# A recommendation model on one core: dots of two samples in one matmul, and the front in another order

### What is the reference?

```python
x = numerical_input                                   # [1024, 13]
for w, b in bot_params:                               # 13 -> 512 -> 256 -> 128
    x = jax.nn.relu(x @ w.T + b)
bottom = x
emb = jax.vmap(lambda tbl, idx: tbl[idx])(emb_tables, categorical_inputs.T)   # 26 tables
concat = jnp.concatenate([bottom[:, None, :], jnp.transpose(emb, (1, 0, 2))], axis=1)
inter = jnp.einsum('bnd,bmd->bnm', concat, concat)    # 27 x 27 dots of each sample
ti, tj = jnp.tril_indices(NUM_TABLES + 1, -1)
inter_flat = inter[:, ti, tj]                         # 351 pairs
y = jnp.concatenate([bottom, inter_flat, pad], axis=1)
for w, b in top_params[:-1]:                          # 480 -> 1024 -> 1024 -> 512 -> 256
    y = jax.nn.relu(y @ w.T + b)
w, b = top_params[-1]
return y @ w.T + b                                    # -> 1
```

### Which lines change?

The dots take two samples in one matmul: the stationary operand is 64 columns of `vT` (two samples, each padded from 27 to 32 slots), the moving one 52 columns (26 features of each of the two), and two column tiles of 64 stand in place of four of 32. Half of each result, the products of two different samples, is not read. A half of 64 samples now fills both banks of `dots` and not one, so the dots of a half wait for the copies of the half just before it. The ring of gathered rows is counted in single rows, 23 in all, with 8 semaphores for landings. In the front, the plans are in another order: the turns and dots of tile 0 stand further ahead among the blocks of the bottom network, and tile 1's first turn comes later. Of the first 8 loads of weights the high part is first rounded by ScalarE into PSUM, from where VectorE takes the low part, and ScalarE takes most of the copies that make the high parts; ScalarE has every third block of the bottom network and not every second. Three of the six moves of a half go through ScalarE's DMA queue in three of the 16 halves. Three matmuls on zeros and one activation stand at the start.

```diff
--- before.py
+++ after.py
@@ -26,13 +26,17 @@
 TURNS = (4, 3, 3, 3)
 TURN0 = tuple(sum(TURNS[:q]) for q in range(4))
 TURN_GROUPS = 2 * len(TURNS) * TILES
-RING = 6
-SLOT = TABLES + 1
+FETCHES = COLS * 2 * TILES
+RING = 23
+LANDINGS = 8
+SLOT = 32
+FEATURES = TABLES + 1
 
 QUAD = 4
-QROWS = HALF // QUAD
+TWOS = HALF // 2 // QUAD
 SMALL = 14
 ONES_ROW = 95
 PAD_ROW = 127
@@ -77,8 +81,19 @@
 BOT_ORDER = bottom_order()
 
-VIA = 0
+VIA = 8
 STAGED = 512
+HIGH_ON_DVE = (13, 15)
+BOT_ON_ACT = [j for j in range(len(BOT_ORDER)) if j % 3 == 0]
+BOT_ON_DVE = [j for j in range(len(BOT_ORDER)) if j % 3 != 0]
+SPLIT_MOVES = ((0, 1), (1, 1), (7, 1))
+WARM = 3
 
@@ -114,20 +129,20 @@
 BIAS_COLS = 1792
 
 PE_PLAN = """
-    bbbbbbbbbbbbbTbbTbbbTbbTbTbTbbdTbbTbTdbTmmmTfmTmmmfdTmTmTmmTfmmfdTTmmmfTTfmmmdmmfTTyfmmfmmmTmmmT
...
+    bbbbbbbbbbbTbbbbbTTbTbbbbdTbTbbTbTbdbbmmTmTmfTfmmTmTdmmmTmfmTTfdmmTTmmTffmmmTmfmmfyTdmTmfmmmmTmf
...
     mfmmyfmmfmmmmmmfmmfmmmffmmfy
 """
 ACT_PLAN = """
-    rrrrhrrbbsrrvhrrvrhvreeerebvhreeeevbshHsvhHeeevebhvHHehveeebsHvHeeeeRbvyHsHvHeHeeebsHvHvRysHveee
...
+    rrhwwrhwrwbbshrwwrvhwvwhrwweeervehrwhvwwbhweeMeerwswhhbvhsHHhvheeeebvHvhHeeeMvebhsHHvRsHyeeveHeb
...
 """
 DVE_PLAN = """
-    rrhlrrlrshrlvrrlrvhrlvrlreveeerhllveeeerhlslcvholcsloevhelvcleeochloevleeechclovosceeecevocsovcv
...
+    rrrrllrrlrvlrsrllrvrlrlrlrleveerrvellrleereellslllcvclovoslveleehcleocvloehelvececloosvcccsoveee
...
 """
 
@@ -154,13 +169,13 @@
         w_lo = sb("w_lo", [P, W_COLS], F32R)
         bottom = sb("bottom", [P, B], F32)
         ident = sb("ident", [P, P], F32)
-        ident_r = sb("ident_r", [P, P], F32R)
         vec = sb("vec", [P, sum(VECS)], F32)
         bias4 = sb("bias4", [P, 1], F32)
         bias = sb("bias", [P, BIAS_COLS], F32)
         rows_of = sb("rows_of", [P, TILES * TABLES], I32)
-        gathered = sb("gathered", [P, RING * max(TURNS), D], F32)
+        gathered = sb("gathered", [P, RING, D], F32)
         vT = sb("vT", [P, P, SLOT], F32)
+        vT_flat = vT[:].rearrange("p s m -> p (s m)")
         pairs = sb("pairs", [P, 2, 2, 3, HALF], F32)
         dots_j = sb("dots_j", [SMALL, SMALL, HALF], F32)
         y = sb("y", [P, TILES], F32)
...
...
@@ -230,11 +246,19 @@
 
         def rows_landed(G):
 
-            return 16 * sum(TURNS[g % 4] for g in range(G % RING, G + 1, RING))
+            return rows_in[G % LANDINGS], 16 * TURNS[G % 4] * (G // LANDINGS + 1)
+        def first_fetch(G):
+            return COLS * (G // 4) + TURN0[G % 4]
+        def group_of(fetch):
+            return next(G for G in range(TURN_GROUPS) if fetch < first_fetch(G) + TURNS[G % 4])
 
         def bottom_read(j):
 
-            return (bottom_dve if j % 2 else bottom_act), j // 2 + 1
+            if j in BOT_ON_ACT:
+                return bottom_act, BOT_ON_ACT.index(j) + 1
+            return bottom_dve, BOT_ON_DVE.index(j) + 1
 
         def bottom_of(t):
 
@@ -252,7 +276,9 @@
 
         def weights_whole(n):
 
-            return (w_hi_act if n % 2 else w_hi_dve), n // 2 + 1
+            if n in HIGH_ON_DVE:
+                return w_hi_dve, HIGH_ON_DVE.index(n) + 1
+            return w_hi_act, n + 1 - sum(m < n for m in HIGH_ON_DVE)
 
         def bank(t, i):
 
@@ -263,6 +289,17 @@
 
         def layer_out(n):
             return (s_h1, s_h2, s_h2)[n]
+        def move_rows(queue, t, h, r):
+            at, j = 32 * r + big_rows(r), small_first(r) - 1
+            queue.dma_start(pairs[at:at + small_rows(r), t % 2, h].rearrange("p c b -> p (c b)"),
+                            dots_j[0:small_rows(r), j:j + 3].rearrange("p j b -> p (j b)")
+                            ).then_inc(pairs_in[h], 16)
+        def move_first(queue, t, h):
+            queue.dma_start(pairs[31:32, t % 2, h, 0:2].rearrange("p c b -> p (c b)"),
+                            dots_j[0:1, 0:2].rearrange("p j b -> p (j b)")).then_inc(pairs_in[h], 16)
+            queue.dma_start(pairs[63:64, t % 2, h, 1], dots_j[1:2, 1]).then_inc(pairs_in[h], 16)
 
         block = ctx.enter_context(nc.Block())
 
@@ -289,22 +326,14 @@
             sp.dma_start(bias[:], biases.to_broadcast([P, BIAS_COLS])).then_inc(bias_in, 16)
             sp.dma_start(bias4[:], last_bias.to_broadcast([P, 1])).then_inc(bias_in, 16)
 
-            def move_pairs(t, h):
-                d = t % 2
+            for t, h in HALVES:
                 sp.wait_ge(small_act, 2 * t + h + 1)
                 sp.wait_ge(small_dve, 2 * t + h + 1)
-                for r in reversed(range(4)):
-                    at = 32 * r + big_rows(r)
-                    j = small_first(r) - 1
-                    sp.dma_start(pairs[at:at + small_rows(r), d, h].rearrange("p c b -> p (c b)"),
-                                 dots_j[0:small_rows(r), j:j + 3].rearrange("p j b -> p (j b)")
-                                 ).then_inc(pairs_in[h], 16)
-                sp.dma_start(pairs[31:32, d, h, 0:2].rearrange("p c b -> p (c b)"),
-                             dots_j[0:1, 0:2].rearrange("p j b -> p (j b)")).then_inc(pairs_in[h], 16)
-                sp.dma_start(pairs[63:64, d, h, 1], dots_j[1:2, 1]).then_inc(pairs_in[h], 16)
-            for t, h in HALVES:
-                move_pairs(t, h)
+                for r in (3, 2, 1):
+                    move_rows(sp, t, h, r)
+                if (t, h) not in SPLIT_MOVES:
+                    move_rows(sp, t, h, 0)
+                    move_first(sp, t, h)
             sp.wait_ge(y_done, TILES)
             sp.dma_start(out.rearrange("(p t) o -> p (t o)", p=P), y[:]).then_inc(y_out, 16)
             sp.wait_ge(y_out, 16)
@@ -321,16 +350,18 @@
             nc.gpsimd.affine_select(out=ident[:], in_=ident[:], compare_op=ALU.not_equal, fill=1.0, base=0,
                                     pattern=[[-1, P]], channel_multiplier=1).then_inc(ident_done, 1)
             pool.wait_ge(idx_steps, 4)
+            freed = 0
             for G in range(TURN_GROUPS):
-                if G >= RING:
-                    pool.wait_ge(turn_done, G - RING + 1)
-                    pool.sem_inc(part_free, 1)
                 for e in range(TURNS[G % 4]):
-                    c = COLS * (G // 4) + TURN0[G % 4] + e
+                    c = first_fetch(G) + e
+                    if c >= RING and group_of(c - RING) >= freed:
+                        freed = group_of(c - RING) + 1
+                        pool.wait_ge(turn_done, freed)
+                        pool.sem_inc(part_free, 1)
                     nc.gpsimd.indirect_dma_start(
-                        gathered[:, max(TURNS) * (G % RING) + e, :], None, tables,
+                        gathered[:, c % RING, :], None, tables,
                         bass.IndirectOffsetOnAxis(ap=rows_of[:, c:c + 1], axis=0)
-                    ).then_inc(rows_in[G % RING], 16)
+                    ).then_inc(rows_landed(G)[0], 16)
 
         @block.tensor
         def _(pe):
@@ -357,39 +388,33 @@
                 last.then_inc(bottom_done, 1)
 
             def turn(G):
-                pe.wait_ge(rows_in[G % RING], rows_landed(G))
+                pe.wait_ge(*rows_landed(G))
                 if G == 0:
                     pe.wait_ge(ident_done, 1)
                 if G >= 2:
                     pe.wait_ge(vT_act if G % 2 else vT_dve, G // 2)
                 for e in range(TURNS[G % 4]):
                     last = nc.tensor.transpose(turned[:, G % 2, e * P:(e + 1) * P],
-                                               gathered[:, max(TURNS) * (G % RING) + e, :], ident[:])
+                                               gathered[:, (first_fetch(G) + e) % RING, :], ident[:])
                 last.then_inc(turn_done, 1)
 
             def dot(t, h):
                 pe.wait_ge(vT_dve, 4 * t + 2 * h + 2)
                 pe.wait_ge(vT_act, 4 * t + 2 * h + 2)
                 pe.wait_ge(vT_bottom, 2 * t + h + 1)
-                if t > 0:
-                    pe.wait_ge(big_act, 2 * t + h - 1)
-                    pe.wait_ge(big_dve, 2 * t + h - 1)
-                for a in range(QROWS):
-                    for q in range(QUAD):
-                        s = HALF * h + QROWS * q + a
-                        last = nc.tensor.matmul(dots[32 * q:32 * q + SLOT, h, a * TABLES:(a + 1) * TABLES],
-                                                vT[:, s, :], vT[:, s, 1:SLOT], start=True, stop=True,
-                                                tile_position=(0, 32 * q))
+                if 2 * t + h > 0:
+                    pe.wait_ge(big_act, 2 * t + h)
+                    pe.wait_ge(big_dve, 2 * t + h)
+                else:
+                    pe.wait_ge(pads_set, 1)
+                for u in range(2):
+                    for a in range(TWOS):
+                        for q in range(2):
+                            s = HALF * h + HALF // 2 * u + 2 * (TWOS * q + a)
+                            last = nc.tensor.matmul(dots[64 * q:64 * q + 64, u, 2 * a * TABLES:2 * (a + 1) * TABLES],
```

(87 more changed lines are left out.)

### What does the profiler show before the change?

One profiled execution on the slowest core, in us unless ns is written; L12 is line 12 of the kernel. 1 busy time (PEld: TensorE's weight loads), 2 busy tenths in 40 slices (PEclk: granted clock), 3 DMA queues, 4 the chain that ended last, 5 costly groups with the idle time before them and its releaser, 6 DMA issues.

```text
span 342.2 us, 8795 instructions
## 1 busy us (share of the span) xinstructions
PE 311.1 (91%) x3632; PEld 258.2 (75%) x3632; DVE 181.7 (53%) x359; ACT 128.8 (38%) x311; POOL 207.3 (61%) x216
## 2 busy tenths in 40 slices
PE   4999863998889997999989998999999999978995
PEld 2667652887778896888868897889888988877884
DVE  3367676669847273353647274637664553352132
ACT  2225544253626062252437053526462352141011
POOL 5777777777777777777677777777777710000000
PEclk9999986899989998999999999999999999999999
DMA  6999322222222222222222222322222200000000
GB/s 218 374 386 369 114 56 53 47 59 46 53 50 57 53 61 48 55 60 54 50 51 60 56 58 48 58 58 59 52 56 59 54 21 1 3 5 0 0 2 0
DMA packets 13851, 25.37 MB, mean 74 GB/s; under 512 B 5754, under 2 KB 7770, under 8 KB 13812
## 3 DMA queue, kind: packets, MB, share of 16 engines
q0 software_dynamic: 6656, 13.64, 18.2%
q1 hardware_dynamic: 7156, 11.17, 9.2%
HBM read 24.31 MB, written 0.00 MB: 71 GB/s over the span
## 4 chain that ended last, share of the span: by engine, by line
PE 74%; SPq 6%; DMA 5%; issue 5%; POOL 4%; DVE 3%; ACT 2%; ACTq 0%; POOLq 0%; DVEq 0%
PE acc L411 50%; PE dots L380 7%; PE acc L355 6%; PE flipped L428 5%; PE turned L366 5%; SPq L299 5%; POOL gathered L330 4%; DMA pairs<-dots_j 3%; DMA gathered<-tables,rows_of 2%; DVE dots_j L469 1%; PE flipped L435 1%; SPq L302 1%; DVE wide L644 1%; ACT xs L539 1%; DMA vec<-vecs 0%
## 5 line engine op out<-in xcount | busy, mean ns | idle before, releaser
L330 POOL DMA_INDIRECT gathered<-tables,rows_of x208 | 205.8, 990 | 66.6 <-issue 59.1
L411 PE MATMUL acc<-w_hi,s_h 128*128 128x256 f32 (+1 forms) x576 | 151.7, 340 | 3.5 <-DVE s_h L650 1.2
L411 PEld LDWEIGHTS acc<-w_hi,s_h 128*128 128x128 f32 x576 | 100.6, 190 | 17.0 <-issue 5.2
L411 PE MATMUL acc<-w_lo,s_h 128*128 128x256 f32 (+1 forms) x288 | 95.5, 332 | 0.0
L411 PEld LDWEIGHTS acc<-w_lo,s_h 128*128 128x128 f32 x288 | 54.8, 190 | 4.6
L545 ACT ACTIVATE s_h<-flipped 128x512 fp32r<-128x512 f32 (+1 forms) x48 | 25.9, 541 | 71.1 <-PE flipped L428 70.2
L411 PE MATMUL acc<-w_hi,xs 128*128 128x512 f32 x128 | 47.7, 424 | 5.2 <-DVE xs L627 4.0
L650 DVE SCALAR_TENSOR_TENSOR s_h<-flipped,s_h 128x512 fp32r<-128x512 f32 (+1 forms) x48 | 28.9, 603 | 31.6 <-ACT s_h L545 31.1
L644 DVE TENSOR_TENSOR wide<-acc,bias 128x256 f32<-128x256 f32 (+1 forms) x40 | 21.2, 530 | 43.1 <-PE acc L411 42.8
L463 ACT COPY vT<-turned 128x384 f32<-128x384 f32 x32 | 29.9, 935 | 24.4 <-PE turned L366 24.0
L463 DVE COPY vT<-turned 128x512 f32<-128x512 f32 (+1 forms) x32 | 34.0, 1064 | 8.3 <-PE turned L366 7.8
(11 more groups left out here) (38 smaller groups left out, 188.6 us busy)
## 6 DMA issues: line engine op xcount, KB each, us to landing
w_raw<-w SPq DMA_DIRECT2D x17, 512.0 KB, 13.6
gathered<-tables,rows_of POOLq DMA_INDIRECT x208
bias<-biases SPq DMA_DIRECT2D x1, 896.0 KB, 12.7
bw_sb<-bw SPq DMA_DIRECT2D x1, 512.0 KB, 3.9
pairs<-dots_j SPq DMA_DIRECT2D x16, 10.5 KB
pairs<-dots_j SPq DMA_DIRECT2D x16, 8.2 KB
pairs<-dots_j SPq DMA_DIRECT2D x16, 6.0 KB
pairs<-dots_j SPq DMA_DIRECT2D x16, 3.8 KB
```

The lines of the kernel that those rows point to most:

```text
L330: nc.gpsimd.indirect_dma_start(gathered[:, max(TURNS) * (G % RING) + e, :], None, tables, bass.IndirectOffsetOnAxis(ap=rows_of[:, c:c + 1] ...
L411: last = nc.tensor.matmul(acc[:, bank(t, i), 0:cols], h[:, k, part, :], w[:, at:at + cols], start=(k == 0 and f == 0), stop=(k == KCH[n] - ...
```

### How fast was the old version?

| what | before |
|---|---|
| time, median of 3 runs | 344.43 us (343.6 to 344.8) |
| time of the profiled execution | 344.01 us |
| span of the profiled execution | 342.2 us |
| TensorE matmuls busy | 311.1 us (91%), 3632 records |
| VectorE busy | 181.7 us (53%) |
| ScalarE busy | 128.8 us (38%) |
| GpSimd busy | 207.3 us (61%) |
| mean granted TensorE clock | 0.975 of full speed |

### What happened to the run time?

New time over old: 0.970, so faster.

The kernel after took 334.28 us (median of 4 runs, 333.56 to 334.59) against 344.62 us before (4 runs, 343.6 to 345.52): 10.3 us less, a ratio of 0.970 with a 95% interval of 0.967 to 0.973. The forecast was 338.5 us. In the experiments some executions of a kernel fell into a slower state; the medians and ratios given for them leave these out.

What follows compares the result with a forecast made beforehand. TensorE was taken to bound the kernel, with the gather-paced front left to win. 344.4 - 7.5 (front) - 1 (clock) + 2 (given back) + 0.6 (dots, put at 0 to 1) = 338.5 us, range 332.5 to 345.

Steps and rivals of the forecast that it cites:

- 7.5 us on the front: Front, up to layer 0 of tile 0: earlier dots 4.5 us, unstretched gathers 1 us, split moves about 2 us; 7.5 us saved.
- That TensorE bounds the kernel: Whole kernel: TensorE is the bound, most of its slices at nine tenths; the front, paced by gathers, is left to win.
- The 4.5 us from turning tile 0 first: Front: only tile 0's eight groups are turned first, so its second half's dots start some 4.5 us earlier.
- The 1 us for gathers that are not stretched: Front: the ring of 23 and fewer VectorE copies of weights may spare a slow gather like the 1.86 us one, 1 us.
- The 2 us from splitting the moves: Front, pair moves after the second half's dots: three of six on ScalarE's queue instead of SyncE's save about 2 us.
- The 1 us of clock: Layer 0 of tile 0: first 12 matmuls take 400 ns each, 230 normal, as idleness cost clock; perhaps 1 us won.
- The 2 us given back later: Loss of 2 us in tile 0's wait for low weights and waits for gathers lagging closer behind TensorE.
- The dots, 0 to 1 us: Dots of 16 halves: 64 records take 1.5 us a half against 1.66, near nothing won; 0 to 1 us put on them.
- the strongest way to slower: Dots: unhidden weight load doubles, 53 ns a record, 3.4 us a half, kernel 367 us; slower overall had chance 0.15.
- Waiting for the whole copy of the half before: Dots of each half: waiting for the previous half's whole copy costs nothing, as halves are 16 us apart.

### Why was the prediction right in its direction and short in its size?

The forecast was 338.5 us, the sum 344.4 - 7.5 - 1 + 2 + 0.6; the kernel took 334.28 us against 344.62 before.

**The main cause.** TensorE waits less, 16.8 us in the whole and not 31.1, because the front works in an order that reaches tile 0's pairs sooner and because GpSimd's gathers run ahead unstretched. It was busy for 4.7 us more. These two parts of the change carry some 6.4 of the 10.3 us.

The first is the new order of the steps, with the new sharing of blocks and roundings between ScalarE and VectorE. Tile 0's first pieces on pair features started at 52.99 us and not at 58.80. They started at 52.8 to 53.0 us too with the PSUM way of the weights taken out of the kernel after, with the split of the pair moves taken out, and with the old dots put back, in an execution without a long hold. Put alone into the kernel before, order and sharing gave 340.8 us, a ratio of 0.991 (0.986 to 0.995), 3.1 us less. The later part of the new order, behind the old front, lost 5 us (348.7 us, ratio 1.015), so the gain needs the front's part.

The second is the rounding into PSUM of the first 8 loads of weights. Taken alone out of the kernel after, it cost 3.3 us (337.6 against 334.3). It keeps the gathers ahead of TensorE: without it the last gather of tile 0 was issued 2.2 us later, and TensorE waited 3.0 us for gathered rows between 76 and 87 us.

The split of the pair moves, taken out alone, cost 2.0 us, which the intervals don't resolve; the old dots cost 0.6 us side by side with the kernel after (a first, wider set of runs had 336.5 us), which is none that can be told. What of the last 4 us belongs to the split, the dots, the ring, the zeros at the start or to the parts acting together stays open; ring and zeros were not tried alone. One lead: in two of three profiled executions with the old dots in the new order TensorE held for over 4 us at the first half's dots, and in none with the new dots for more than 1.2 us.

**Where the forecast fell short.** It put 7.5 us on the front, and the pieces on pair features came 5.8 us earlier. The span was 9.6 us shorter in the whole (332.6 against 342.2), so 3.8 us came behind that mark, where the forecast had 2 us going back. The front was priced too high and what follows it with the wrong sign; that the sum still lay near is in part luck.

**That TensorE bounds the kernel: right; that the front is what can be won: half of it.** Of the 14.3 us of waiting saved, 7.3 lie ahead of 62 us, 3.7 between 62 and 140 us and 3.3 behind. And 91% busy did not mean that a microsecond of busy time is one of span. With the old dots put back into the kernel after, TensorE was busy for 308.1 us and not 314.0, and the time stayed (334.9 against 334.3 us).

**The 4.5 us from turning tile 0 first: not from that turn alone.** The prediction held that the second half's dots waited only because tile 1's first turn stood ahead of them in TensorE's order. With this turn moved behind the dots alone, the kernel took 345.0 us (ratio 1.002, 0.998 to 1.006) and the pieces began 0.4 us earlier. VectorE's own plan copied that turn ahead of the dots' results, so the wait moved from one engine to the next. The prediction read one engine's plan and one wait in the chain; three plans had to move together. Together they brought 3.1 us at the pieces, in an execution that had lost 4.2 us in a hold, and 3.1 us in the time.

**The 1 us for gathers that are not stretched: the right mechanism, sized too small.** It was drawn from one gather of 1.86 us. In the kernel before, seven of the gathers up to 45 us took from 1.22 to 1.86 us. Four of them began while VectorE subtracted two operands in SBUF, three while it rounded weights from SBUF to SBUF, and each ended 0.8 us after that operation. In the kernel after none up to there took more than 1.11 us, the last gather of tile 0 was issued at 35.97 us in place of 38.95, and all gathers together took 201.1 us in place of 205.8. Without the PSUM way four stretched ones of 1.35 to 1.79 us came back up to 45 us and the kernel lost 3.3 us.

The Trainium skill (SBUF — State Buffer, section SBUF: two separate sides) says that VectorE and GpSimd share one pair of ports as an exclusive lock, which a VectorE operation with two operands in SBUF also takes against a GpSimd operation that reads SBUF. By that rule an indirect gather, which reads its indices from SBUF, would wait for such a subtraction. The trace agrees: during the one at 26.22 us a gather began and took 1.35 in place of 0.94 us, and subtractions with an operand in PSUM stretched none in the front. The same page of the Trainium skill (Who interferes with whom) tells of a probe in which an operation of this kind did not stall GpSimd's DMAs; for the indirect gathers of this kernel the measurement differs, and it decides.

**The 2 us from splitting the moves: not seen at the pieces.** From the second dots to the pieces it took 9.76 us with the split and 10.75 without, 1.0 us of the 2. But the pieces started at the same time, 52.99 and 53.02 us. The issuing on ScalarE is not free: in the kernel after its block of the bottom network waited behind the three moves, and TensorE waited 2.69 us for it, where it waited 0.7 us without the split.

**The 1 us of clock: not seen where it was read.** The prediction took it from the first pieces on pair features, which began at the lower of the two levels. In the kernel after they did so again: the granted clock from 52 to 56 us was 0.57, where it was 0.50 before from 56 to 60 us. Elsewhere it rose, from 0.95 to 1.00 between 62 and 140 us, and in the first 40 us it fell from 1.00 to 0.83. That fall cost nothing that can be told: another execution with 0.99 there took 334.23 us against 334.45, and TensorE waited 3.3 us for the gathers in it. TensorE's busy time outside the dots and the zeros fell from 284.5 to 279.7 us; how much of this is clock stays open, as the mean granted clock was 0.975 and 0.974.

**The 2 us given back later: did not come, and the PSUM way is what kept them away.** TensorE's idle time from 62 to 140 us fell from 6.8 to 3.1 us. The longest wait for a gathered row from 140 us on was 0.4 us, and the wait for low weights of 0.8 us is gone. The feared wait for gathers that lag closer behind TensorE is real: without the PSUM way, the gathers 2.2 us later, it came as 3.0 us between 76 and 87 us.

**The dots, 0 to 1 us: right for the time, mis-sized for TensorE.** The forecast was 1.5 us a half, from streaming alone; it measured 2.0 us (64 records in 2.08 us, 31 ns each at full clock, where 47 ns over two column tiles would give 23). That is 6.6 us over 16 halves, between the forecast and the strongest way to slower, which had 3.4 us a half. The time did not follow: put alone (with the ring) into the kernel before, the new dots gave 345.5 us, ratio 1.003 (0.999 to 1.007). Part of the cost falls into idle time, and with the old dots came holds of up to 4.7 us within or behind their 128 records, in which nothing that the profile shows is waited for.

**Waiting for the whole copy of the half before: free, as forecast.** No wait for such a copy stands among TensorE's waits.

### What carries over to other kernels?

Before a step is moved in one engine's order, read in the others' orders what stands between its result and its use: a wait taken away there reappears one engine further if their order stays. Where GpSimd's gathers set the pace, count what VectorE runs with both operands in SBUF and what it rounds from SBUF to SBUF. Give the first an operand in PSUM and the second to another engine, even at the price of a copy on an engine with room. And a busy share of 91% is no licence to add or subtract busy time one for one: test it by taking the suspected cost out alone. Last, follow a delay beyond the stage that it should hit: here gathers that were 2.2 us late at 38 us left the first pieces where they were and cost TensorE 3.0 us from 76 us on.

### What did the runs show of the hardware?

- An indirect gather that begins while VectorE subtracts two operands in SBUF, or rounds from SBUF to SBUF, ends 0.81 to 0.83 us after that operation, if that is later than its usual 0.94 us. All seven stretched gathers in the first 45 us of the kernel before follow this: the one begun at 35.54 us, 0.17 us into a subtraction of 1.22 us, took 1.86 us.
- Two column tiles of 64 with 52 moving columns in float32 ran at 31 ns a record (64 in 2.0 us), four column tiles of 32 with 26 columns at about 12 ns (128 in 1.5 us). Per sample that is 2.0 / 64 = 31 ns against 1.5 / 64 = 23 ns: packing two samples in one matmul, half of whose results are thrown away, lost a third.
- The copies from PSUM to `vT` became faster with its slot of 32 numbers in place of 27, the same elements written: median 853 against 942 ns on ScalarE, 962 against 1056 ns on VectorE. Over 64 copies that is near 6 us of both engines together. It is the slot and not the dots: with the old dots and the slot of 32 the medians were 852 and 970 ns.
- TensorE held for 0.63 us in one execution and for 4.68 us in another of the same program at the same place, the 123rd record of a run of 128 short matmuls. The kernel with the old dots spread over 3.6 and 4.5 us in its two sets of runs, the kernel with the new ones over 1.0 and 1.7 us.
